# Final sums of a recurrent MoE block by accumulating DMA, and a new order of small work on VectorE and GpSimd

### Which function is being tuned?

```python
x = L0_attn_x                       # (4, 512, 256) float32
xn = layernorm(x)
x = x + attn_ref(xn, ...) + ffn_ref(xn, ...)

# attn_ref: gated recurrence, then a dense FFN
h = rmsnorm(xn, pre_norm_w)
a, i, v = sigmoid(h @ w_a + decay_bias), sigmoid(h @ w_i), h @ w_v
rec = chunked_scan(a, sqrt(clip(1 - a*a)) * (i * v))      # chunks of 64
x1 = xn + rec @ out_proj_w
gate, up = split(rmsnorm(x1, ffn_norm_w) @ w_gate_up)     # FFN = 1024
attn = x1 + silu(gate) * up @ w_down

# ffn_ref: 8 experts, the best two per token
y = sum over the two experts of prob * (relu(xn @ w_fc[e])**2 @ w_proj[e])
```

### What does the change do?

The loads into `sums`, the `sums` tiles and VectorE's `add_sum` go. GpSimd's queue issues eight accumulating DMAs in their place, which add `acc_dram[u]` of sequence b onto `X[b]` in SBUF: first those of `acc_dram[0]` for sequences 3, 0, 1, 2, then, each after its first has landed, those of `acc_dram[1]` in the same order. The second half of the last store moves from ScalarE's queue to SyncE's. Beside this, the order of small work changes: `statistics(1)` goes ahead of `split_h(0)`, `gated_value(0, 0)` ahead of `split_h(1)`, `experts()` is five steps earlier, `weights_lo(14..16)` and parts of the last scans move, and on GpSimd `root_x(4)` goes ahead of `gates_lo(2)`.

```diff
@@ SyncE
-            sp.wait_ge(fc_done, NB)
-            for i in (NB - 2, NB - 1):
-                sp.wait_ge(*added(i))
-            for b in range(B):
-                for u in range(2):
-                    sp.dma_start(sums[u][b][:, :, :], acc_t[u][b]).then_inc(sums_loaded[b], 16)
             for b in range(B - 1):
-                sp.wait_ge(sums_added, b + 1)
+                sp.wait_ge(acc_added[b], 32)
                 sp.dma_start(out_t[b], X[b][:, :, :]).then_inc(out_stored, 16)
-            sp.wait_ge(out_ready, 1)
-            sp.dma_start(out_t[B - 1][:, 0:2, :], X[B - 1][:, 0:2, :]).then_inc(out_stored, 16)
+            for side in range(2):
+                sp.wait_ge(out_ready, side + 1)
+                sp.dma_start(out_t[B - 1][:, 2 * side:2 * side + 2, :],
+                             X[B - 1][:, 2 * side:2 * side + 2, :]).then_inc(out_stored, 16)
@@ ScalarE
-                        act.wait_ge(out_ready, 2)
-                        act.dma_start(out_t[B - 1][:, 2:4, :], X[B - 1][:, 2:4, :]).then_inc(out_stored, 16)
@@ VectorE
-            def add_sum(u, b):
...
-                ins = V.tensor_tensor(X[b][:, :, :].rearrange(flat), X[b][:, :, :].rearrange(flat),
-                                      sums[u][b][:, :, :].rearrange(flat), ALU.add)
...
             def add_down(b):
-                dve.wait_ge(sums_added, b + 1)
+                dve.wait_ge(acc_added[b], 32)
...
             normalise_first(1)
+            statistics(1)
             split_h(0)
-            statistics(1)
             split_router()
             statistics(2)
             statistics(3)
             normalise_x(2)
+            gated_value(0, 0)
             split_h(1)
-            gated_value(0, 0)
...
             up(0)
+            gated_value(3, 1)
             lanes(2)
-            gated_value(3, 1)
...
             cumulate(1, 0)
+            recur(1, 0)
             up(2)
-            recur(1, 0)
+            experts()
             split_gu(2)
             cumulate(1, 1)
             up(3)
             block_list()
+            recur(1, 1)
             split_gu(3)
-            recur(1, 1)
             up(4)
             signal(2, 0)
             split_gu(4)
-            experts()
...
             split_h2(1)
+            weights_lo(14)
             up(7)
-            weights_lo(14)
+            weights_lo(15)
+            weights_lo(16)
...
-                        if i == 0:
-                            weights_lo(15)
                         if i >= 1:
                             block_middle(i - 1)
                         block_square(i)
                         block_weight(i)
-                        if i == 0:
-                            weights_lo(16)
...
-                        if d in (14, 15) and v == 0:
-                            cumulate(3, d - 14)
-                        if (d, v) in ((14, 2), (15, 1)):
-                            recur(3, d - 14)
+                        if d in (15, 16) and v == 0:
+                            cumulate(3, d - 15)
+                        if d in (15, 16) and v == 1:
+                            recur(3, d - 15)
@@ GpSimd
+            def add_sum(u, b):
+                pool.dma_start(X[b][:, :, :], acc_t[u][b], accum_op=ALU.add).then_inc(acc_added[b], 16)
...
             root_x(3, slice(J, 2 * J))
+            root_x(4, slice(2 * J, 3 * J))
             gates_lo(2)
-            root_x(4, slice(2 * J, 3 * J))
...
+            for i in (NB - 2, NB - 1):
+                pool.wait_ge(*added(i))
+            pool.wait_ge(h2_ready, B)
+            add_sum(0, B - 1)
+            for b in range(B - 1):
+                pool.wait_ge(down_added, b + 1)
+                add_sum(0, b)
+            for b in (B - 1, 0, 1, 2):
+                pool.wait_ge(acc_added[b], 16)
+                add_sum(1, b)
```

More of the change, by code:

```diff
@@ L125, in recurrent_moe_block @@
         Waiv_at = Wpj_lo_at
-        sums = [[put(f"sums{u}_{b}", [P, J, D], F32, at + 4 * KB * b) for b in range(B)]
-                for u, at in enumerate((Wfc_hi_at, Wfc_lo_at))]
         Waiv = halves("Waiv", [P, K, 3 * D], Waiv_at, Waiv_at + 6 * KB)
@@ L231, in recurrent_moe_block @@
         down_half = sem("down_half")
-        sums_loaded, sums_added = [sem(f"sums_loaded{b}") for b in range(B)], sem("sums_added")
+        acc_added = [sem(f"acc_added{b}") for b in range(B)]
         xg_loaded = [sem(f"xg_loaded{u}") for u in range(XG)]
@@ L1385, in _ @@
                         block_middle(NB - 1)
-                    b = d - (LAST + 4)
                     if d < B * M - 1:
                         up(d)
-                        if b >= 0:
-                            add_sum(0, b)
                         split_gu(d)
-                        if b >= 0:
-                            add_sum(1, b)
                     else:
```

### What did one profiled run look like?

How to read it: one execution, slowest core, us unless ns; L and a number is a source line. 1 busy time by engine, 2 the same in 40 slices (tenths; PEclk the granted TensorE clock), 3 DMA queues, 4 the chain that set the end, 5 groups by cost and what they waited for, 6 DMA issues and landing times.

```text
span 293.4 us, 5643 instructions
## 1 busy us (share of the span) xinstructions
PE 281.3 (96%) x1826; PEld 249.5 (85%) x1826; DVE 202.6 (69%) x464; ACT 170.7 (58%) x364; POOL 148.4 (51%) x140
## 2 busy tenths in 40 slices
PE   6799999999899999999999999999998999999995
PEld 5587988888788888898988798999988999898895
DVE  3796999999888978845447786645555555453894
ACT  2677868998739654535656544537466555532231
POOL 4799002144660026775776777657776766620000
PEclk9999999999999999999999999999999999999999
DMA  6999990019983011443343433433344344539842
GB/s 166 354 371 383 385 395 9 0 11 248 207 207 59 0 39 38 56 73 63 58 79 61 73 61 69 75 56 62 70 75 76 70 73 47 62 46 359 280 144 71
DMA packets 33373, 36.92 MB, mean 126 GB/s; under 512 B 5185, under 2 KB 30529, under 8 KB 33313
## 3 DMA queue, kind: packets, MB, share of 16 engines
q0 software_dynamic: 9616, 13.01, 27.1%
q1 hardware_dynamic: 20528, 21.18, 22.1%
q10 hardware_dynamic: 3200, 2.36, 2.4%
HBM read 24.68 MB, written 13.96 MB: 132 GB/s over the span
## 4 chain that ended last, share of the span: by engine, by line
PE 77%; ACT 9%; DVE 5%; DMA 4%; issue 3%; POOL 0%; SPq 0%; ACTq 0%
PE ps L383 65%; PE ps L622 5%; PE ps L451 5%; DMA Wgu_lo<-in_L_attn_w_gate_up_dram 3%; DMA X<-in_L_attn_x_dram 2%; ACT gain L792 1%; ACT h L804 1%; ACT gain L787 1%; PE ps L464 1%; ACT L792 1%; ACT hT_hi L765 1%; PE ps L397 1%; ACT X L750 1%; ACT h2T_hi L812 1%; DVE Wpj_lo L1193 1%
## 5 line engine op out<-in xcount | busy, mean ns | idle before, releaser
L1484 POOL DMA_INDIRECT xg<-xh_dram,gather_u x39 | 46.7, 1197 | 50.2 <-DVE picks L1255 38.5
L1493 POOL DMA_INDIRECT acc_dram<-yb,gather_u x39 | 62.2, 1595 | 16.2 <-issue 9.1
L383 PE MATMUL ps<-h2T_hi,Wgu_hi 128*128 128x512 f32 (+1 forms) x132 | 41.3, 394 | 1.8 <-DVE h2T_lo L1086 0.9
L383 PE MATMUL ps<-h2T_lo,Wgu_hi 128*128 128x512 f32 (+1 forms) x132 | 42.9, 386 | 0.0
L383 PE MATMUL ps<-h2T_hi,Wgu_lo 128*128 128x512 f32 (+1 forms) x132 | 40.1, 385 | 0.0
L1272 DVE TENSOR_TENSOR aT_lo<-ps,aT_hi 128x256 fp32r<-128x256 f32 x39 | 16.5, 424 | 28.8 <-ACT aT_hi L866 24.9
L383 PE MATMUL ps<-Wd_hi,guT_hi 128*128 128x256 f32 x128 | 36.2, 283 | 0.0
L383 PE MATMUL ps<-Wd_hi,guT_lo 128*128 128x256 f32 x128 | 36.2, 283 | 0.0
L383 PE MATMUL ps<-Wd_lo,guT_hi 128*128 128x256 f32 x128 | 36.2, 282 | 0.0
L1198 DVE TENSOR_TENSOR gu<-gu,ps 128x512 f32<-128x512 f32 x31 | 21.3, 686 | 16.4 <-PE ps L383 14.7
L824 ACT ACTIVATE gu<-ps 128x512 f32<-128x512 f32 x31 | 18.4, 594 | 21.8 <-PE ps L383 21.8
(11 more groups left out here) (184 smaller groups left out, 678.8 us busy)
## 6 DMA issues: line engine op xcount, KB each, us to landing
sums<-acc_dram SPq DMA_DIRECT2D x8, 512.0 KB, 7.7
acc_dram<-zero SPq DMA_DIRECT2D x1, 2176.0 KB, 15.3
Wgu_raw<-in_L_attn_w_gate_up_dram SPq DMA_DIRECT2D x4, 512.0 KB, 8.7
Wfc_raw<-in_L_ffn_w_fc_dram SPq DMA_DIRECT2D x4, 512.0 KB, 14.3
xh_dram<-X ACTq DMA_DIRECT2D x4, 512.0 KB, 7.7
Wpj_raw<-in_L_ffn_w_proj_dram SPq DMA_DIRECT2D x4, 512.0 KB, 4.6
X<-in_L_attn_x_dram SPq DMA_DIRECT2D x3, 512.0 KB, 7.3
out_dram<-X SPq DMA_DIRECT2D x3, 512.0 KB, 3.7
```

The lines of the kernel that those rows point to most:

```text
L383: return nc.tensor.matmul(dst, lhs, rhs, start=start, stop=stop, skip_group_check=group)
L1484: pool.indirect_dma_start(out=xg[i % XG][:, :], out_offset=None, in_=xh_dram, in_offset=bass.IndirectOffsetOnAxis(ap=gather_u[:, i:i + 1], ...
L1493: pool.indirect_dma_start(out=acc_dram[i % 2], in_=yb[i % YB][:, :], in_offset=None, compute_op=ALU.add, out_offset=bass.IndirectOffsetOnA ...
```

### What were the times without the change?

| | |
|---|---|
| time, median of 3 runs | 295.33 us (295.12 to 295.76) |
| profiled execution: its time, its span | 295.12 us, 293.4 us |
| busy TensorE / VectorE / ScalarE / GpSimd | 281.3 / 202.6 / 170.7 / 148.4 us |
| granted TensorE clock | 1.00 |
| q0, the queue that GpSimd fills | 13.01 MB, 27.1% of the DMA engines' span |
| q1, the queue that SyncE fills | 21.18 MB, 22.1% |
| TensorE's waits in the view of waits | 2.8 (start), 1.0, 0.9 (two rows), 0.8, 0.7, 0.5, 0.5 us

### What did the forecast say?

TensorE was taken to bound the kernel. Its path, with 2.0 us lost at the start, ends at 295.4; the accumulation moves the span's end near 298; 1.9 more gives about 300, taken as 299.0 us, range 296.0 to 304.0.

### Faster or slower?

Slower: a run takes 2.7% more time than it did.

The changed kernel takes 302.37 us (median of 4 runs, 302.01 to 303.77) against 295.23 us: ratio 1.0272, 95% interval 1.0224 to 1.0320. The profiled execution took 301.88 us, with a span of 300.1 us where it was 293.4 us. It is the fastest of 13 executions on record (301.88 to 305.81 us, mean granted clocks of 0.988 to 0.997), so the traces compare the changed kernel at its best.

The account below looks back on a forecast made before the run.

Parts of the forecast that it names:

- TensorE bounds the kernel, and what counts is where it is made to wait: Whole kernel: TensorE is busy 281.3 of 293.4 us; the change counts where TensorE waits and behind its end.
- Statistics of sequence 1 ahead of the first split, 2.0 us: Start: statistics delay the low-half split; TensorE loses about 2.5 us, later waits give some back, 2.0 us counted.
- The other moves on VectorE and GpSimd I count as nothing, or a few tenths either way: Remaining reordered small work on both engines: no cost or gain beyond a few tenths of a us.
- The accumulation, 2.6 us over TensorE's path: End: 4.19 MB at 164 GB/s take 25.6 us; span ends near 298, against 295.4 by TensorE's path.
- The sum: Whole kernel: span near 298 plus 1.9 us gives about 300 us, taken as 299.0 because the rate is a mean.
- The case in which the kernel was to be faster: Start, end and around 100 us: early X1, accumulation over 200 GB/s, weight splits out of the way; 294.6 us, chance 0.12.

### Why the direction was right and the size too small

**TensorE bounds the kernel, and what counts is where it is made to wait: right.** It is busy 281 to 282 us before and after, and 5.2 us of the 6.7 us that the span grew are waits of TensorE ahead of its last stretch.

**Statistics of sequence 1 ahead of the first split, 2.0 us: right in kind, over in size.** They were expected to start at about 11 us, take 2.6 us and cost TensorE 2.5 us, less something taken up later. The input had landed by 9.97 us and they took 2.0 us, so the wait was 0.90 us in the trace of the changed kernel and the stretch up to 37 us is 1.2 us longer. The statistics moved alone, in the kernel before, take 296.87 us, 1.1 us more. The size differs from execution to execution: with the same order the wait was 2.00 us in two other traces, where one small operation of these statistics (`negm`, 128x4) took 0.85 and 1.04 us instead of 0.17 while GpSimd ran a 1.04 us product of its own. In the kernel before it took 0.71 us, beside a GpSimd operation as well; that is how the 2.6 us came to be expected. The Trainium skill, Trainium Architecture — The Big Picture, section What this means for kernel authors, says that VectorE and GpSimd share a port pair by an exclusive lock; these rows agree in that VectorE's operation ends as GpSimd's does (12.91 and 12.89 us in one of the traces), and no run took GpSimd's operation away.

**"The other moves on VectorE and GpSimd I count as nothing, or a few tenths either way": wrong, and this is the step that failed.** The stretches behind the start, up to the last transposes, are 4.0 us longer, more than half of the 6.7 us by which the span grew. This is the main cause of the measured outcome: work of VectorE that nobody was waiting for was put ahead of splits that TensorE was waiting for. With all the moves in and the loads and additions at the end as before, the kernel took 302.53 us; with the accumulation in and none of the moves, 297.77 us, against 295.31 us.

- From 69 to 83 us TensorE waits three times, 2.5 us in all, for the low half of the FFN activation. The recurrence now stands ahead of the up product and the expert table ahead of the split. Rows of the timeline after:

```profile
73.49 1.22 DVE L1062 TENSOR_TENSOR_SCAN dec<-dec,gi 128x512 f32<-128x512 f32 x1
74.63 0.66 DVE L1189 TENSOR_TENSOR gu<-gu,ps 128x512 f32<-128x512 f32 x1
...
76.81 0.69 DVE L1194 TENSOR_TENSOR guT_lo<-gu,guT_hi 128x512 fp32r<-128x512 f32 x1
```

  and TensorE's row that waits for it:

```profile
77.56 0.39 PE L376 MATMUL ps<-Wd_hi,guT_hi 128*128 128x256 f32 x1 [1.11 <-DVE guT_lo L1194]
```

  The same up product and its split before, 4.1 and 3.8 us earlier:

```profile
70.53 0.69 DVE L1198 TENSOR_TENSOR gu<-gu,ps 128x512 f32<-128x512 f32 x1
...
73.00 0.67 DVE L1203 TENSOR_TENSOR guT_lo<-gu,guT_hi 128x512 fp32r<-128x512 f32 x1
```

  The stretch is 2.0 us longer. With the recurrences, `gated_value(3, 1)` and the expert table put back, and the weight splits too, the waits for that half are gone and the stretch is 0.35 us over before; with nothing but the statistics at the start moved it is 0.55 us over, so that rest comes with the start.

- Near 100 us two weight splits stand ahead of the split of the first expert block's tokens:

```profile
101.69 2.35 DVE L1184 TENSOR_TENSOR Wpj_lo<-Wpj_raw,Wpj_hi 128x1024 fp32r<-128x1024 f32 x2
103.96 0.42 DVE L1242 TENSOR_TENSOR xgT_lo<-ps,xgT_hi 128x256 fp32r<-128x256 f32 x1
```

  and TensorE's row behind it:

```profile
104.52 0.51 PE L376 MATMUL ps<-Wfc_hi,xgT_hi 128*128 x2 [0.97 <-DVE xgT_lo L1242]
```

  Before, only one such split stood ahead of it, and the product did not wait:

```profile
98.74 0.42 DVE L1263 TENSOR_TENSOR xgT_lo<-ps,xgT_hi 128x256 fp32r<-128x256 f32 x1 [0.17 <-ACT xgT_hi L852]
...
99.53 0.40 PE L383 MATMUL ps<-Wfc_hi,xgT_hi 128*128 x2
```

  The stretch that ends at this product is 1.77 us longer than before; with only the weight splits put back it is 0.01 us longer, while the stretch behind it grows by 0.3 us.

- The last scans, moved by one FFN step, meet the two additions of the down product (`take_down`), and the split of an expert block's tokens comes late at 190 us: TensorE waits 1.22 us there, where the kernel before waits 0.49 us at another place. The stretch to 255 us is 0.2 us longer with all of the change, and 0.5 us with the weight splits put back. This move was not tried alone. With all the moves put back and only the accumulation in, the stretch is 155.82 us against 155.80, and with only the statistics at the start moved 155.83; with the moves between 60 and 100 us put back it is still 156.35, with the wait of 1.2 us. So the 0.5 us go with the last scans by exclusion.

**The accumulation, 2.6 us over TensorE's path: right in kind, over in size.** The rate was taken from a mean over the whole queue, 164 GB/s. With the DMA engines full it is 191 to 199 GB/s, against 356 for plain loads. The sum let the last store start behind the accumulations and two other stores, 2.6 us after TensorE's path would allow it. With the accumulation alone the last accumulation landed by 289.76 us, about when TensorE ended, and the last store started when TensorE's last product allowed it, from 290.18 us. What it lost was its landing: the last two stores land 3.8 to 3.9 us after their issue, not 2.2, because three stores of 512 KB that used to be done by 285 us are still in the DMA engines. (Both halves were issued by SyncE here, the second by ScalarE before; that was not tried apart, but the half that SyncE stores in both kernels lands as late.) The profiled span is 295.0 us, 1.6 us over before, all of it behind TensorE's last transposes. The additions were off the path on VectorE before: the last one was done at 286.5 us, ahead of TensorE's last product at 290, so nothing was gained by taking them away. The Trainium skill, Collectives: The Full Stack, section The bandwidth ceiling: the fold count and why AG ≠ RS ≠ AR, says of the reduction in a collective that the inline addition costs through its second source read, about halving the rate; 191 to 199 against 356 GB/s is near that, and no run here shows the reads by themselves.

**The sum.** The forecast was 299.0 us, 3.7 us over before; the kernel took 302.37 us, 7.1 us over. The terms were 2.0 us of start, nothing for the other moves, and 2.6 us for the end, which makes about 300 us, and 1.0 us was taken off again because the rate was a mean. The traces give 1.2, 4.0 and 1.5, together the 6.7 us of the span. (The sum also added 1.9 us between span and time; the profiled executions have 1.7 and 1.8.) That 302.37 us still lies inside the range of 296 to 304 us is partly luck: two terms that were too large covered in part for one that was missing. The case in which the kernel was to be faster rested on an early input of sequence 1, an accumulation at over 200 GB/s and weight splits out of the way at 100 us. The input was early (9.97 us), but its statistics still held up the split; the rate came near (191 to 199 GB/s); the weight splits worked the wrong way round.

### What carries over to other kernels?

On an engine that runs its list in order, sort each operation by what waits for it next and how long, not by its own engine's load: VectorE was 69% busy, and yet pieces of 1.6 to 2.4 us of work without a waiter, put ahead of a 0.4 to 0.7 us split, went into TensorE's time. When a diff moves many small items, lay each beside the row of the engine that consumes the item behind it. Moving work from an engine that hides it to the DMA engines is a loss if their transfers then run into the last stores: with 4.19 MB at 191 to 199 instead of 356 GB/s the end came 1.6 us later.

### What did the runs show that was not expected?

- TensorE's granted clock can fall to 0.50, 1.2 GHz, within the first 20 us, and stay there for about 3.4 to 6.8 us (an estimate from the windows of four traces). In two traces it fell in the stretch of a wait of 2.00 us, and a pair of products then took 1.05 to 1.22 us instead of 0.63; in two others it fell between 8 and 10 us, ahead of that place. In the worst trace the output projection came at 42.25 us, 3.7 us later than in the changed kernel's trace. In the trace with a 0.90 us wait the clock stayed at 1.00.
- It seems to happen without the change too: 8 of 13 executions of the kernel before, on one occasion, had a mean clock under 0.995, and their times went up to 297.52 us. A difference of 1 us in this kernel is read better from the stretches between marks, which repeat within 0.05 us in four traces (45.87, 45.87, 45.86, 45.84), than from a median of four runs.
- With the accumulation alone, GpSimd took 5.3 us to issue the first four accumulating DMAs, and waited 5.9 us in all for landings before the next four; the DMA engines stayed full all the same (a share of 1.23 to 1.24 in every window from 270 to 284 us).
